# A two-layer decoder on one core: gate products moved by a slot, fills begun by another queue, a third payload buffer

## What was changed

The preparation order becomes x, pre, v, cum, a, m, with new slots; VectorE takes `lf` (the log forget gates) after the third tile's product and not after the second's; ScalarE reads `v` out in the third slot; SyncE begins all fills after its loads; there are three payload buffers, the third in the memory of the decay operands (`dd`). The count of mask products, AGAIN = 6, stays.

```diff
-NPAY = 2
+NPAY = 3
-ML_AT = {NT - 1: ["x", "pre"], NT: ["cum", "a"], NT + 1: ["m", "v"]}
+ML_AT = {NT - 1: ["x", "pre"], NT: ["v", "cum"], NT + 1: ["a", "m"]}
-MP = ["x", "pre", "cum", "a", "m", "v"]
+MP = ["x", "pre", "v", "cum", "a", "m"]
-MSLOT = {(0, 1): "x", (1, 0): "pre", (2, 0): "cum", (2, 1): "a", (3, 0): "m", (3, 1): "v"}
+MSLOT = {(0, 1): "x", (1, 0): "pre", (2, 0): "v", (2, 1): "cum", (3, 0): "a", (3, 1): "m"}
...
-        dd = sb("dd", [96, 2, 2, CW])
+        dall = sb("dall", [P, 4 * CW])
+        dd = dall[0:96, :].rearrange("p (u s k) -> p u s k", u=2, s=2)
...
-        pay = early[:, 0:2 * NPAY * TPC * ROW].rearrange("p (s u t k) -> p s u t k", s=2, u=NPAY, t=TPC)
+        one = 2 * TPC * ROW
+        pay = [ap.rearrange("p (s t k) -> p s t k", s=2, t=TPC) for ap in (early[:, 0:one], early[:, one:2 * one], dall[:, 0:one])]
...
             for c in range(2, NCH):
                 load(c)
+            fill_t = xg.rearrange("(p k r) c -> k p (r c)", p=P, r=4)
+            sp.wait_ge(zeroed_rest, N_REST)
+            for k in range(N_FILL):
+                sp.dma_start(fill_t[k], filler[:, :]).then_inc(G["filled"], 16)
...
             for n in range(NT):
                 c, i = divmod(n, TPC)
-                for k in range(n * N_FILL // NT, (n + 1) * N_FILL // NT):
-                    fill(k)
                 ml_decay(n)
                 if n:
                     ml_out(n - 1)
                 if c + 1 < NCH:
-                    for ph in (("x",), ("pre",), (), ("m", "v"))[i]:
+                    for ph in (("x",), ("pre",), ("v",), ("m",))[i]:
                         ml_prepare(c + 1, 1 - c % 2, ph)
...
+                    if more and i == 2:
+                        ml_prepare(c + 1, 1 - u, "lf")
                     for k in range(2):
                         if more and (i, k) in MSLOT:
                             ml_prepare(c + 1, 1 - u, MSLOT[i, k])
-                    if more and i == 1:
-                        ml_prepare(c + 1, 1 - u, "lf")
```

More of the change, by code:

```diff
@@ L308, in decoder @@
         gT = sb("gT", [P, 2 * P])
-        gxT = early[:, 2 * NPAY * TPC * ROW:2 * NPAY * TPC * ROW + CW]
+        gxT = early[:, 4 * TPC * ROW:4 * TPC * ROW + CW]
         tmp = sS[:, 2, :].rearrange("p (u k) -> p u k", u=2)
@@ L435, in decoder @@
             "x_norm", "x_kept", "gap", "exp", "top", "total", "pos", "meta",
-            "sent0", "sent1", "filled", "w_in", "dve",
+            "sent0", "sent1", "sent2", "filled", "w_in", "dve",
             "xt", "xt_up", "h1", "sil", "h2", "hid", "ht", "ht_up", "y", "y_up", "var", "rstd", "shift", "normed", "stored")}
@@ L466, in _ @@
                 sp.dma_start(dst[:, :], src).then_inc(w_in, 16)
-            sp.dma_start(dd[:, :, :, :].rearrange("p u s k -> p (u s k)"), ml_d).then_inc(w_in, 16)
+            sp.dma_start(dall[0:96, :], ml_d).then_inc(w_in, 16)
             sp.dma_start(scl[:, 0:1], ffn_s).then_inc(w_in, 16)
@@ L614, in send @@
                     g.wait_ge(G["x_kept"], c + 1)
-                g.indirect_dma_start(xg[:, :], bass.IndirectOffsetOnAxis(idx[w][:, k:k + 1], 0), pay[:, s, w, t, :], None,
+                g.indirect_dma_start(xg[:, :], bass.IndirectOffsetOnAxis(idx[w][:, k:k + 1], 0), pay[w][:, s, t, :], None,
                                      bounds_check=NEXP * REGION - 1, oob_is_err=False).then_inc(G[f"sent{w}"], 16)
@@ L688, in gate @@
                     for t in range(TPC):
-                        mm = pe.transpose(psX[:, t * P:(t + 1) * P], pay[:, 0, c % NPAY, t, 0:P], ident)
+                        mm = pe.transpose(psX[:, t * P:(t + 1) * P], pay[c % NPAY][:, 0, t, 0:P], ident)
                 elif ph == "gl":
@@ L994, in item @@
                     act.copy(gxT, psX[:, :]).then_inc(A["mix_free"], 1)
-                    act.copy(pay[:, 1, c % NPAY, :, 0:P], pay[:, 0, c % NPAY, :, 0:P]).then_inc(G["x_kept"], 1)
+                    act.copy(pay[c % NPAY][:, 1, :, 0:P], pay[c % NPAY][:, 0, :, 0:P]).then_inc(G["x_kept"], 1)
                     return
@@ L1106, in ml_out @@
                 act.copy(sums[:, c % 2, t, :], psV[:, 0:264]).then_inc(M["ctx_done"], 1)
-            fill_t = xg.rearrange("(p k r) c -> k p (r c)", p=P, r=4)
-            def fill(k):
-                act.dma_start(fill_t[k], filler[:, :]).then_inc(G["filled"], 16)
             for n in range(NT):
                 c, i = divmod(n, TPC)
-                for k in range(n * N_FILL // NT, (n + 1) * N_FILL // NT):
-                    fill(k)
                 ml_decay(n)
@@ L1276, in ranks @@
                 dve.tensor_copy(idx[c % NPAY].rearrange("p (s t) -> p s t", s=2), pos).then_inc(G["pos"], 1)
-                dve.tensor_copy(pay[:, :, c % NPAY, :, P:P + 1].bitcast(U32),
+                dve.tensor_copy(pay[c % NPAY][:, :, :, P:P + 1].bitcast(U32),
                                 moc[:, M_ID:M_ID + 2 * NT].bitcast(U32).rearrange("p (s n) -> p s n", s=2)[:, :, bass.ts(c, TPC)].unsqueeze(3))
@@ L1281, in ranks @@
                 g_chain.link(dve.reciprocal(best, least))
-                dve.tensor_copy(pay[:, 0, c % NPAY, :, P + 1:P + 2], best.unsqueeze(2))
-                dve.tensor_tensor(pay[:, 1, c % NPAY, :, P + 1:P + 2], best.unsqueeze(2), gap[u].unsqueeze(2), ALU.mult).then_inc(G["meta"], 1)
+                dve.tensor_copy(pay[c % NPAY][:, 0, :, P + 1:P + 2], best.unsqueeze(2))
+                dve.tensor_tensor(pay[c % NPAY][:, 1, :, P + 1:P + 2], best.unsqueeze(2), gap[u].unsqueeze(2), ALU.mult).then_inc(G["meta"], 1)
             def g_norm(c):
@@ L1290, in g_norm @@
                     n = c * TPC + t
-                    ins = dve.tensor_scalar(pay[:, 0, w, t, 0:P], xres[:, n, :], mv[:, n, 0:1],
+                    ins = dve.tensor_scalar(pay[w][:, 0, t, 0:P], xres[:, n, :], mv[:, n, 0:1],
                                             rstd[:, bass.ts(n, 1)], ALU.subtract, ALU.mult)
```

## The computation

```python
log_fg = log_sigmoid(fgate_preact); cs = cumsum(log_fg)
log_D = where(mask, cs[..., :, None] - cs[..., None, :] + igate_preact, -inf)
max_log_D = max(log_D, axis=-1); D = exp(log_D - max_log_D)
C = qk * D                                  # 8 heads of 16
normalizer = maximum(abs(sum(C)), exp(-max_log_D))
h = einsum(C / (normalizer + EPS), v)       # then a layernorm of each head
...
gate_logits = x @ Wg.T; top_v, top_i = top_k(gate_logits, 2)
gating = softmax(where(mask, gate_logits, -inf))
out = sum_e gating[e] * (silu(x @ W1[e].T) * (x @ W2[e].T)) @ W3[e].T
x = layernorm(x + out)
```

## Where the time went without the edit

| what | us |
|---|---|
| time, median of 3 runs | 1268.38 (1266.22 to 1269.16) |
| the profiled execution, its time | 1268.93 |
| the profiled execution, its span | 1267.0 |
| PE busy from 200 to 400 us (mLSTM stage), of 200.00 | 183.32 |
| granted TensorE clock there | 0.80 |
| granted TensorE clock from 475 to 1120 us | 0.93 |

### Profiler output for the unedited kernel

How to read it: one execution, slowest core, us unless ns; L and a number is a source line. 1 busy time by engine, 2 the same in 40 slices (tenths; PEclk the granted TensorE clock), 3 DMA queues, 4 the chain that set the end, 5 groups by cost and what they waited for, 6 DMA issues and landing times.

```text
span 1267.0 us, 39698 instructions
## 1 busy us (share of the span) xinstructions
PE 1032.5 (81%) x16487; PEld 722.2 (57%) x16487; DVE 793.0 (63%) x2013; ACT 598.7 (47%) x888; POOL 640.4 (51%) x595
## 2 busy tenths in 40 slices
PE   5889878998995358999989998899988723999980
PEld 2556565655563244666666666666665622888870
DVE  2556574455553874777788787887777732554545
ACT  4666643334331005766756565666556301343434
POOL 4555440233336534566558575766767434444443
PEclk9999988977777557999999899999999856999995
DMA  7010002222112000000000000000002001122217
GB/s 213 19 36 19 3 2 76 95 77 102 68 69 76 1 1 2 3 4 3 3 3 20 2 16 7 13 9 12 12 14 96 9 20 53 56 58 57 59 32 199
DMA packets 47304, 51.24 MB, mean 40 GB/s; under 512 B 5556, under 2 KB 35765, under 8 KB 46790
## 3 DMA queue, kind: packets, MB, share of 16 engines
q1 hardware_dynamic: 33304, 22.66, 6.4%
q10 hardware_dynamic: 9504, 17.58, 3.7%
q0 software_dynamic: 4320, 8.47, 1.9%
HBM read 20.55 MB, written 28.58 MB: 39 GB/s over the span
## 4 chain that ended last, share of the span: by engine, by line
PE 53%; DVE 20%; ACT 9%; issue 8%; POOL 6%; DMA 1%; SPq 0%; ACTq 0%; POOLq 0%; DVEq 0%
PE psS L952 7%; PE psT L778 6%; PE psS L768 5%; DVE small L1300 4%; PE psV L793 4%; PE psV L966 4%; POOL sS L579 4%; PE psT L867 3%; PE psX L732 3%; ACT sS L1039 3%; PE psV L799 3%; DVE rec L1306 3%; PE psS L755 2%; ACT kv L1030 2%; PE psX L680 2%
## 5 line engine op out<-in xcount | busy, mean ns | idle before, releaser
L579 POOL TENSOR_TENSOR sS<-sS,small 128x512 f32<-128x512 f32 x320 | 327.1, 1044 | 265.0 <-DVE small L1300 264.2
L1300 DVE TENSOR_REDUCE small<-sS 128x16 f32<-128x1024 f32 x160 | 194.7, 1217 | 144.7 <-ACT sS L1039 144.2
L1039 ACT COPY sS<-psS 128x1024 f32<-128x1024 f32 x160 | 162.4, 1015 | 151.3 <-PE psS L768 151.0
L778 PE MATMUL psT<-cst,sS 128*128 128x128 f32 x1280 | 179.4, 284 | 0.7 <-ACT PT L1044 0.7
L778 PEld LDWEIGHTS psT<-cst,sS 128*128 128x128 f32 x1280 | 141.4, 144 | 62.7 <-issue 54.6
L1044 ACT ACTIVATE PT<-psT 128x1024 f32<-128x1024 f32 x160 | 165.0, 1031 | 8.8 <-PE psT L778 8.8
L1306 DVE RECIPROCAL rec<-psV 128x128 f32<-128x128 f32 x160 | 151.9, 949 | 10.1 <-PE psV L799 9.6
L658 POOL DMA_INDIRECT yg<-kv x71 | 68.9, 970 | 106.6 <-DVE kv L1543 104.7
L793 PE MATMUL psV<-PT,kv 128*32 128x64 f32 x5120 | 106.5, 224 | 19.7 <-DVE q L1307 15.2
L768 PE MATMUL psS<-kv,q 32*64 32x256 f32 x2560 | 113.3, 411 | 2.9 <-ACT q L1033 1.9
L793 PEld LDWEIGHTS psV<-PT,kv 128*32 128x32 f32 x5120 | 81.2, 111 | 48.0 <-issue 35.8
(11 more groups left out here) (200 smaller groups left out, 1694.1 us busy)
## 6 DMA issues: line engine op xcount, KB each, us to landing
xg<-filler ACTq DMA_DIRECT2D x66, 260.0 KB, 2.4
kv<-xg SPq DMA_DIRECT2D x71, 65.0 KB
kv<-in_w_e SPq DMA_DIRECT2D x1, 2736.0 KB, 9.6
xs<-in_x SPq DMA_DIRECT2D x8, 256.0 KB, 2.9
vm<-in_ctx SPq DMA_DIRECT2D x8, 256.0 KB, 3.3
ctxT<-yg SPq DMA_DIRECT2D x8, 256.0 KB, 3.9
sS<-yg SPq DMA_DIRECT2D x8, 256.0 KB, 4.7
out<-xres SPq DMA_DIRECT2D x8, 256.0 KB, 2.5
```

The costliest lines, as they stand in the source:

```text
L579: g.tensor_tensor(p, p, spread(rmax[n % 3][:, 8 * h:8 * h + 8].unsqueeze(2), [P, 8, SEQ]), ALU.subtract).then_inc(A["shifted"], 1)
L778: mm = pe.transpose(psT[:, j * P:(j + 1) * P], sS[:, n % 4, j * P:(j + 1) * P], ident)
L1039: act.copy(sS[:, n % 4, :].rearrange("p (i k) -> p i k", i=ROWS), sS_bank[:, :, 0:256]).then_inc(A["copied"], 1)
L1300: dve.tensor_reduce(rmax[n % 3], sS[:, n % 4, :].rearrange("p (h k) -> p h k", h=16), AX.X, ALU.max).then_inc(A["peak"], 1)
```

## Timing with the edit

Slower: a run takes 1.1% more time than it did.

| | before | after |
|---|---|---|
| time, median us | 1267.3 (1265.8 to 1269.2, 4 runs) | 1281.24 (1280.2 to 1282.9, 4 runs) |
| ratio after to before, 95% interval | | 1.0111 (1.009 to 1.0131) |
| span of the profiled execution, us | 1267.0 | 1278.6 |
| first logits of the mLSTM stage, at us | 197.97 | 199.60 |
| its last head variance (the pow on GpSimd), at us | 419.59 | 435.75 |

The change makes the kernel 13.9 us slower, and the interval lies clear of no change. The two profiled executions differ by 11.6 us, and the landmarks say where: 1.6 us before the mLSTM loop (the stage from its first logits to its last pow), 14.5 us in it (221.62 us from the first logits to the last pow before, 236.15 after), 5.0 us in the stretch from there to the end of the second attention stage (598.6 against 603.6), minus 10.2 us in the routing tail (46.03 against 35.81), and 0.7 us in the experts.

A forecast was written before the change was run, and what follows sets the result against it. The prediction took an mLSTM chunk as a 27.32 us loop through all engines, not TensorE alone, and the tail as held by buffer waits: 1268.4 + 15 - 10.3 = 1273 us, range 1252 to 1288.

The forecast's parts named there:

- the mLSTM stage with +15 us: Gated stage, about 202 to 398 us: new waits were to cost 2 us more per chunk, 7 chunks, +15 us.
- the routing tail with -10.3: Before the experts: VectorE's 10.34 us wait for sends holding the old buffer was to go, about -10.3 us.
- The third buffer: Routing tail: a plain gain of about 10.3 us, since nothing else hides VectorE's wait or GpSimd's 13.47 us idle.
- the running sum would wait for the copies of the values: mLSTM chunk: the sum shares a bank with the values, so it waits for ScalarE's copies; no size given.
- the late gate transposes: mLSTM chunk: transposes behind the last tile's mask products and scores; 3.56 us less one 1.04 us product, new TensorE idle.
- the late correction of the log forget gates: mLSTM chunk: the change was to take away VectorE's 2.57 us wait for ScalarE's logarithm; no separate gain stated.
- the freed wait: mLSTM chunk: VectorE's 2.57 us wait for ScalarE's logarithm in the old order, which the change takes away.
- The fills: Fills leave ScalarE, where they ran beside its work; the prediction gave that nothing.

## Review

### Why the prediction was right in direction and wrong in size

The forecast was 1273 us, 4.6 slower than the 1268.4 it started from; the measured loss is 13.9 us.

- **The step that failed: what the sum counted, and in the mLSTM stage which wait it priced.** The sum counted two places, the mLSTM stage with +15 us and the routing tail with -10.3. In the profiled executions these were +16.2 and -10.2. The second attention stage, which the forecast left at nothing, took 5.0 us more, and that is the largest part of the 9.3 us between the forecast and the measured change. The rest is 1.2 us of the mLSTM stage, 0.7 us in the experts, and 2.3 us by which the medians lie further apart than the two profiled executions. And the +15 is near 16.2 by luck, for it was worked out from the wrong wait, as told below.
- **The third buffer: right.** It was to take 10.3 us from the tail. From the last `rstd` to the experts' first transpose it is 35.8 us and was 46.0, 10.2 less. With the old order of the preparations put back and the buffer and fills kept, the kernel took 1256.8 us.
- **The main cause of the outcome: the new order of the mLSTM preparations.** Alone it took the kernel from 1269.1 to 1292.4 us; undoing it in the changed kernel gave 1256.8 and not 1281.2 us. Its largest part, by the loops and by the whole times, is the place of the value product: it shares one PSUM bank with the running sum of the forget gates that follows, and that sum has to wait for ScalarE's copies, which stand in ScalarE's stream behind another copy that waits for TensorE. With the values last again and all else late as in the change, the kernel took 1269.6 us, 11.6 less. Between the moment its operand is ready and its start there lie 8.7 us over the seven chunks in the changed kernel and 1.0 with the values last, and the loop got 7.4 to 8.4 us shorter (236.2 us against 228.7 and 227.8). In the trace of the 1269.6 us kernel a further 5.4 us of the gain lie in the second attention stage, and later first logits took 4.4 us back.
- **The 15 us of the mLSTM stage: about the right sum from the wrong terms.** The stage ended 16.2 us later. The forecast saw that the running sum would wait for the copies of the values, but gave that wait no term. The term that it worked out was for the late gate transposes, 3.56 us less a product of 1.04 us as new idle, and 2 us a chunk in all, seven times (which is 14; the sum took 15). That idle is there (1.3 to 2.4 us before the running maxima are turned back), yet with only the values put back the idle stayed and the chunks returned to 27.3 us. Nor is it 2 us a chunk: the five chunks after the first pow grew by 6.7 us together, and 8.5 us came before that pow. In the loop of the profiled executions late gates account for 3.9 us, the values for 8.4, and the late correction of the log forget gates, which took away VectorE's wait and was booked as a gain, costs 2.3. Putting only the transposes back, with the values still ahead, shortened the loop by 4.1 us and the kernel by 8.5, to 1272.7 us.
- **Why the freed wait is worth so little.** A chunk is a loop: GpSimd's pow (of the head variances) and three passes, then VectorE's chain up to the next pow. In the changed kernel the pow at 283.39 us leads to VectorE's restart, its first layernorm statistics, at 292.70, 9.3 us later, and the chain from there to the next pow at 311.46 is 18.8 us; before, the same two parts were 9.3 and 18.0. The 2.57 us that VectorE no longer waits for the logarithm lie in that chain, but it then waits 1.01 us for an exponential that ScalarE can't start sooner, since it loads its function tables twice on the way, 1.07 us for the running sum and 2.18 us for the fourth tile's scores, which TensorE issues behind that sum. And what VectorE does sooner ahead of the restart is lost here: its idle before it grew from 3.18 to 6.30 us. Timeline of the kernel before, GpSimd's last pass and the restart:

```profile
...
305.86 1.26 POOL L633 TENSOR_TENSOR xres<-sS,xres 128x512 f32<-128x512 f32 x1
...
307.16 0.29 DVE L1171 BATCH_NORM_STATS2 stats<-xres 128x6 f32<-128x128 f32 x1 [3.18 <-issue]
...
```

  The Trainium skill, "ScalarE: Activation LUTs", section "What ACT_TABLE_LOAD costs", gives a table switch as a load of about 1283 ns and a drain of about 1380 ns. The trace agrees with the load, 1.28 us at 297.03 us, and shows no drain beside it: the exponential starts at 298.32 us.
- **The start and the first two chunks were not in the sum by themselves.** VectorE waits for no GpSimd pow there that could hide a new wait: from the first logits to the first pow it is 54.6 us and was 46.0, and these 8.5 us are more than half of the loop's 14.5.
- **The second attention stage was taken as unchanged and lost 5.0 us.** The change does not touch its code. The stage's granted clock, busy time and instructions as windows from the last pow to the last `rstd`, before:

```profile
...
core 0: us, PE busy (x) PEld busy (x) DVE busy (x) ACT busy (x) POOL busy (x), PEclk, DMA share, GB/s
419.60:1018.20 598.60, 516.18 (x10998) 355.67 (x10998) 456.12 (x1052) 333.45 (x405) 367.13 (x351) 0.92 0.04 12
...
```

  and after:

```profile
...
core 0: us, PE busy (x) PEld busy (x) DVE busy (x) ACT busy (x) POOL busy (x), PEclk, DMA share, GB/s
435.75:1039.40 603.65, 522.01 (x10998) 360.83 (x10998) 455.80 (x1052) 333.91 (x405) 367.02 (x352) 0.91 0.04 12
...
```

  The count of matmuls is the same and TensorE's busy time is 5.8 us more, at a lower granted clock. One piece of it, between two `rstd`s: 49.1 us at 0.90 after, where it was 45.0 us at 1.00. The three kernels with the values ahead of the running sum have 603.1 to 603.7 us for this stage, the five others 598.2 to 600.8, one trace of each. Why the clock falls more often after that order isn't settled, and it was not tried by itself, so the cause of this 5.0 us stays open.
- **The fills were given nothing.** With the old order in both, buffer and fills together took 12.4 us off where the tail alone shows 10.3; the difference is within the spread of the runs, so nothing here contradicts it.

### What to carry to other kernels

When preparations take turns in one bank, look at the order of their readers on other engines before the free slot on TensorE; here it counted more: a product that fills an idle slot also puts its reader's queue in front of the next user of the bank. Before a wait is moved, follow the loop that sets the period to its slowest hand-over (here GpSimd's 9.3 us and one serial chain on VectorE) and ask whether the chain becomes shorter; here work done sooner ahead of that hand-over only lengthened the wait. Cost the first turns of a loop by themselves, since there other waits can be missing that hide a new one in the steady state (here they were 8.5 of the loop's 14.5 us).

### What was not expected of the hardware

The same code of the second attention stage, with the same 10998 matmuls, took from 598.2 to 603.7 us in eight kernels, and the difference lies in stretches of half clock: in the changed kernel eight transposes that take 1.09 us at full clock took 1.97 us at 663.38 us. The traces show that the three kernels with the values ahead of the running sum are the three longest; they don't show why.

```profile
...
663.38 1.97 PE L784 MATMUL psT<-cst,sS 128*128 128x128 f32 x8
...
```
